# Three of a head's 256 table gathers done row by row from SyncE

**Profiler page.** How to read it: one execution, slowest core, us unless ns; L and a number is a source line. 1 busy time by engine, 2 the same in 40 slices (tenths; PEclk the granted TensorE clock), 3 DMA queues, 4 the chain that set the end, 5 groups by cost and what they waited for, 6 DMA issues and landing times. The chain is left out here.

```text
span 2901.8 us, 31873 instructions
## 1 busy us (share of the span) xinstructions
PE 1609.3 (55%) x7386; PEld 1237.6 (43%) x7386; DVE 2382.5 (82%) x8326; ACT 761.5 (26%) x1884; POOL 1962.0 (68%) x2064
## 2 busy tenths in 40 slices
PE   6847636564556445554555445554556455644545
PEld 6846624453344334442334334442344333533334
DVE  6678889999788888888888888887888878888873
ACT  5737511222122211221122112221122112221222
POOL 0001767777777777777777777777777777777774
PEclk9968855786667656785678657775677557765677
DMA  4200233333333333333333333333333333333332
GB/s 164 92 1 14 78 89 106 108 105 107 106 108 105 107 105 105 108 105 106 105 108 105 106 105 108 105 106 105 105 108 105 106 105 108 105 106 105 105 106 78
DMA packets 109528, 291.26 MB, mean 100 GB/s; under 512 B 34128, under 2 KB 41808, under 8 KB 107344
## 3 DMA queue, kind: packets, MB, share of 16 engines
q0 software_dynamic: 98304, 268.57, 32.2%
q1 hardware_dynamic: 10080, 20.97, 2.1%
q10 hardware_dynamic: 1008, 0.33, 0.0%
HBM read 288.69 MB, written 1.05 MB: 100 GB/s over the span
## 5 line engine op out<-in xcount | busy, mean ns | idle before, releaser
L282 POOL DMA_INDIRECT ring<-table,rows x2048 | 1954.4, 954 | 747.1 <-issue 587.3
L736 DVE SCALAR_TENSOR_TENSOR ps<-ring,wgt,ps 128x256 f32<-128x256 f32 x1792 | 865.8, 483 | 317.7 <-DMA ring<-table,rows 291.0
L1529 PE MATMUL ps<-ident,work 128*128 128x128 f32 x1088 | 261.3, 400 | 525.1 <-PEq L1522 525.1
L1529 PEld LDWEIGHTS ps<-ident,work 128*128 128x128 f32 x1088 | 201.1, 211 | 582.1 <-issue 582.1
L1543 PE MATMUL ps<-pts,work 128*128 128x128 f32 x2176 | 422.1, 361 | 35.3 <-PEq L1541 34.5
L1543 PEld LDWEIGHTS ps<-pts,work 128*128 128x128 f32 x2176 | 385.8, 268 | 83.5 <-issue 81.5
L1514 PE MATMUL ps<-work,qT 128*128 128x512 f32 (+3 forms) x576 | 311.3, 681 | 65.3 <-PEq L1511 65.3
L1249 ACT ACTIVATE pts<-ps 128x512 f32<-128x512 f32 (+2 forms) x320 | 168.7, 533 | 337.9 <-ACTq L1248 337.4
L1241 ACT ACTIVATE work<-ps,nmax 128x128 f32<-128x128 f32 (+15 forms) x128 | 149.4, 1167 | 317.6 <-ACTq L1239 317.6
L1506 PE MATMUL ps<-ident,work 128*128 128x128 f32 x128 | 46.9, 366 | 323.5 <-PEq L1504 323.3
L1514 PEld LDWEIGHTS ps<-work,qT 128*128 128x128 f32 x576 | 125.8, 240 | 196.8 <-issue 196.8
(11 more groups left out here) (234 smaller groups left out, 2696.6 us busy)
## 6 DMA issues: line engine op xcount, KB each, us to landing
ring<-table,rows POOLq DMA_INDIRECT x2048, 2.8
staged<-adj_in SPq DMA_DIRECT2D x16, 1024.0 KB, 4.8
xs<-x_in SPq DMA_DIRECT2D x4, 256.0 KB, 6.5
wpkq<-w_pkq SPq DMA_DIRECT2D x8, 128.0 KB
out<-xs SPq DMA_DIRECT2D x1, 832.0 KB, 4.4
keyd<-pk_keys SPq DMA_DIRECT2D x16, 32.0 KB
wo<-w_o SPq DMA_DIRECT2D x8, 64.0 KB, 2.2
out<-xs SPq DMA_DIRECT2D x1, 192.0 KB, 2.1
```

The lines of the kernel that those rows point to most:

```text
L282: nc.gpsimd.indirect_dma_start(ring[:, t % RING, k, :], None, table_d, bass.IndirectOffsetOnAxis(ap=rows[:, t % RING, k:k + 1], axis=0),). ...
L736: return v.scalar_tensor_tensor(out, row, w, acc_ps, ALU.mult, ALU.add)
L1529: ins = m.transpose(ps[:, 2 + (parity + b) % 2, j % 4 * P:(j % 4 + 1) * P], prob[:, t % 2, j * P:(j + 1) * P], ident[:, :])
```

**Timings so far.**

| | before |
|---|---|
| median of 3 runs | 2908.22 us (2904.25 to 3510.41) |
| profiled execution, its own time | 2903.76 us |
| span of the profile | 2901.8 us |
| GpSimd busy | 1962.0 us (68%), 2064 instructions |
| VectorE busy | 2382.5 us (82%) |
| TensorE busy | 1609.3 us (55%) |
| DMA, software queue (the gathers) | 98304 packets, 268.57 MB, 32.2% of 16 engines |
| DMA, SyncE's and ScalarE's queues | 11088 packets, 21.3 MB, 2.1% |

**Task.**

```python
q = (x @ Wq).reshape(b, n, HEADS, DIM) * DIM ** (-0.5)
kv_scores, indices = _pk(x, Wq_pk, pk_keys)        # the 16 best of 16,384 entries, for each row and head
ind = indices + offsets[None, None, :, None]       # + head * 16384
k = jnp.einsum('bnhk,bnhkd->bnhd', kv_scores, keys_table[ind])
v = jnp.einsum('bnhk,bnhkd->bnhd', kv_scores, values_table[ind])
sim = jnp.einsum('bihd,bjhd->bhij', q, k)
...
attn = jax.nn.softmax(sim, axis=-1)                # causal
out = jnp.einsum('bhij,bjhd->bhid', attn, v)
return out.transpose(0, 2, 1, 3).reshape(b, n, HEADS * DIM) @ Wo
```

**Modification.** For tiles 5, 9 and 14 of each head GpSimd issues only the first 15 gathers. For the sixteenth, SyncE waits until VectorE has written the row numbers and then, for each of the 128 partitions, reads the row number from SBUF into a register and starts a DMA of that one row. VectorE waits for these 128 transfers together with the last quarter of the tile, and for such a tile lets its row numbers settle before it raises the two semaphores.

```diff
@@ -41,6 +41,7 @@
 QUARTERS = 4
 QK = TOPK // QUARTERS
 AHEAD = 4
+ROW_TILES = (5, 9, 14)
 
 
 ROW_SLOTS = (3, 6)
@@ -200,7 +201,7 @@
         qp_full, qp_sb, sim_full, sim_sb, sim_free = sem("qp_full"), sem("qp_sb"), sem("sim_full"), sem("sim_sb"), sem("sim_free")
         best_ready, wexp_ready, rows_full = sem("best_ready"), sem("wexp_ready"), sem("rows_full")
         gathered = [[sem(f"gathered{i}_{q}") for q in range(QUARTERS)] for i in range(RING)]
-        slot_free = sem("slot_free")
+        slot_free, rows_found, rows_in = sem("slot_free"), sem("rows_found"), sem("rows_in")
         kv_full, kt_full, kt_sb = sem("kv_full"), sem("kt_full"), sem("kt_sb")
         s_full, nmax_full, prob_full = sem("s_full"), sem("nmax_full"), sem("prob_full")
         ot_full, ot_sb, proj_full, bank1_free = sem("ot_full"), sem("ot_sb"), sem("proj_full"), sem("bank1_free")
@@ -233,13 +234,28 @@
             sp.wait_ge(const_ok, 1)
             load_head(0)
             sp.dma_start(wo[:, :], wo_d[0]).then_inc(wo_in, 16)
+
+            def take_rows(t):
+
+                sp.wait_ge(rows_found, 1)
+                sp.sem_inc(rows_found, -1)
+                for p in range(P):
+                    r = sp.value_load(rows[p:p + 1, t % RING, TOPK - 1:TOPK], min_val=0, max_val=HEADS * NKV - 1)
+                    sp.dma_start(ring[p:p + 1, t % RING, TOPK - 1, :], table_d[bass.ds(r, 1), :]).then_inc(rows_in, 16)
+
+            take_rows(ROW_TILES[0])
+            take_rows(ROW_TILES[1])
             with sp.Fori(1, HEADS) as h:
                 sp.wait_ge(head_used, 1)
                 sp.sem_inc(head_used, -1)
                 load_head(h)
+                take_rows(ROW_TILES[2])
                 sp.wait_ge(wo_used, 1)
                 sp.sem_inc(wo_used, -1)
                 sp.dma_start(wo[:, :], wo_d[h]).then_inc(wo_in, 16)
+                take_rows(ROW_TILES[0])
+                take_rows(ROW_TILES[1])
+            take_rows(ROW_TILES[2])
             sp.wait_ge(out_ready, 1)
             o = out_d.rearrange("(t p) d -> p t d", p=P)
             sp.dma_start(o[:, 0:T - 3, :], xs[:, 0:T - 3, :]).then_inc(out_done, 16)
@@ -278,7 +294,7 @@
                 pool.sem_inc(rows_full, -1)
                 pool.wait_ge(slot_free, 1)
                 pool.sem_inc(slot_free, -1)
-                for k in range(TOPK):
+                for k in range(TOPK - (t in ROW_TILES)):
                     nc.gpsimd.indirect_dma_start(
                         ring[:, t % RING, k, :], None, table_d,
                         bass.IndirectOffsetOnAxis(ap=rows[:, t % RING, k:k + 1], axis=0),
@@ -716,7 +732,13 @@
                 v.tensor_reduce(rowf[:, :], pick[:, :, :], X, ALU.add).then_inc(dve_done, c.one())
 
             def look_up_5(t):
-                v.tensor_copy(rows[:, t % RING, :], rowf[:, :]).then_inc(rows_full, 1)
+                if t not in ROW_TILES:
+                    v.tensor_copy(rows[:, t % RING, :], rowf[:, :]).then_inc(rows_full, 1)
+                    return
+                v.tensor_copy(rows[:, t % RING, :], rowf[:, :]).then_inc(dve_done, c.one())
+                settle()
+                dve.sem_inc(rows_full, 1)
+                dve.sem_inc(rows_found, 1)
 
             def weigh_1(t):
 
@@ -756,7 +778,11 @@
                                        ALU.mult, ALU.add).then_inc(bank1_free, 1)
 
             def landed(h, t, q):
-                dve.wait_ge(gathered[t % RING][q], h * (16 * QK * (T // RING)) + 16 * QK * (t // RING + 1))
+                per = [16 * (QK - (q == QUARTERS - 1 and s in ROW_TILES)) for s in range(t % RING, T, RING)]
+                dve.wait_ge(gathered[t % RING][q], h * sum(per) + sum(per[:t // RING + 1]))
+                if q == QUARTERS - 1 and t in ROW_TILES:
+                    dve.wait_ge(rows_in, 16 * P)
+                    dve.sem_inc(rows_in, -16 * P)
 
             def sum_even(t, k):
 
```

**Effect.** Slower: a run takes 74.2% more time than it did.

The kernel became slower: 5063.61 us (median of 8 runs, 5053.5 to 5069.65) against 2908.73 us (median of 8 runs), a ratio of 1.742 (95% interval 1.739 to 1.744), 2,155 us more. One of the 8 runs of the kernel before fell in a slower state (3510.41 us) and is left out of the ratio.

A forecast was written before the change was run, and what follows sets the result against it. GpSimd's gathers were taken to bound the kernel; with SyncE's rows a head of 376 plus 71 us is 447 against 320.5, so eight heads add about 1,010 us, giving 3,930 us, range 3,250 to 4,950.

The forecast's parts named there:

- GpSimd's gathers bound the kernel, and 24 of them are worth 30 us: Where the change acts, sixteen gathers take 20.0 us and set VectorE's pitch; removing 24 at 1.25 us saves 30 us.
- a limit of 0.57 us a row: SyncE has 74 us from row numbers to last quarter, so a row could take at most 0.57 us.
- the three waits of a head add: Tile 9's row numbers come only when step 5 ends, so waits at 5, 9 and 14 add: 125 us each, 376 together.
- the steps outside run without GpSimd: Steps 10, 15, 0 and 1 of a head find GpSimd ahead and take VectorE's own 17.7 us each.
- The forecast's sum: Per tile 116 us of rows, 2.6 landing and 6.6 to the next numbers; three tiles plus 71 us make a 447 us head.
- the four other steps: Steps 10, 15, 0 and 1 of each head, at 17.7 us each, 71 us together.
- The sum's 2.6 us for landing: Time added to each row tile, after its 116 us of rows, for landing: 2.6 us.
- a row costs about 0.91 us: On SyncE, a register read plus an issue in series cost about 0.91 us a row, 116 us a tile.
- an issue of 0.61 us: One SyncE transfer issue per row, about 0.61 us, from plain issues standing 0.52 and 0.69 us apart.
- a register read of 0.30 us: SyncE's read of one row number, without a profile row, put at the 0.30 us between two gathers, as a floor.
- eight heads lose eight times what one loses: A head takes 447 us against 320.5, and eight heads add about 1,010 us to the kernel.
- Its upper end: The slow end of the predicted kernel time: 4,950 us, at 1.25 us a row.

**Why the prediction was right in direction and wrong in size.**

**Main cause.** SyncE takes 1.25 us for each of 128 rows in series, so the last row of tiles 5, 9 and 14 arrives 162.3 us after its row numbers are known, while VectorE comes for it after 60 us. VectorE stands about 101 us in each of 24 tiles, 2,422 us in all. The other engines stand with it, and because the numbers of tile 9 come out only once tile 5 is done, the waits add. Runs on both sides of the limit show it. With 48 of the 128 rows (59.8 us a tile) the kernel took 2878.18 us. With the 128 transfers left in and only the reads taken out it took 2875.87 us, and with the reads alone 2908.79 us: at 0.30 and 0.56 us a row each half fits by itself, and the pair does not. With the full work for one tile a head it took 3460.28 us.

**That GpSimd's gathers bound the kernel, and 24 of them are worth 30 us: right.** The kernel with fixed rows gained 32 us on 2907.63 and the one with 48 rows 29 us; in both SyncE kept up.

**That the rows do not fit, with a limit of 0.57 us a row: right, as far as it was tested.** Reads alone, at 0.56 us a row, cost nothing (2908.79 us). Eight reads ahead of eight transfers, at 1.02 us a row, cost 1,387 us over the 2912.27 us that the kernel before took beside it. No run lies between, so the limit itself is not located. At 0.56 us a row VectorE already stood up to 12 us for SyncE in such a tile. That was free, because a head with these waits lasted 311.2 us, less than the 320 us that GpSimd's gathers need.

**That the three waits of a head add, and the steps outside run without GpSimd: right.** With one tile a head left to SyncE, the steps behind the wait took 16.9 and 17.2 us, where GpSimd's pace is 20.0. The forecast's sum with the measured 1.25 us gives 3 x (160 + 2.6 + 6.6) + 71 = 579 us a head, and a head took 582.6. What is left is in the four other steps, put at 71 us, which took 582.6 - 3 x (162.3 + 6.3) = 77. In 3.4 us of that VectorE waits for the first key scores of the new head. The sum's 2.6 us for landing stood in no row that the forecast named. In the tile shown (issues from 2159.1 to 2319.0 us), VectorE went on 1.1 us after the last issue, and 1.3 us, left out of the sum, passed from the row numbers to the first issue. The two errors nearly cancel.

**That a row costs about 0.91 us: this step failed.** It summed an issue of 0.61 us, taken from the loads of a head's weights (32 to 128 KB each), and a register read of 0.30 us, borrowed from the gap between two gathers. A row took 1.25 us, and that alone is 3 x 128 x 0.34 x 8 = 1,044 us of the 1,134 us between the forecast 3,930 and the measured 5,064. The split was wrong as well, in both terms, and the errors went opposite ways: the issue was put too high and the read too low. Issues of fixed rows alone came 0.30 us apart and reads alone 0.56. The pair has two parts that neither shows alone. A read right after an issue takes 0.50 us and not 0.27 (the kernel that alternated reads with fixed rows ran at 1.08 us a row; eight reads ahead of eight transfers brought the read back to 271 ns and the kernel from 5,064 to 4,299 us), and an address held in a register adds 0.17 (1.25 against 1.08), in part as two more instructions of 42 and 29 ns. So 0.56 + 0.30 + 0.22 + 0.17 = 1.25. Why the read waits behind an issue was not tried further.

Of the register loads that the runtime puts around a kernel the Trainium skill says in "Runtime: NRT & Kernel Launch", section "Instruction fetch mechanics", that one costs about 200 ns per register and is a round trip. For this read from SBUF, the same instruction by name, the traces have 269 ns behind another read, 496 ns behind an issue, and a pitch of 0.56 us with the register work that follows it. With that page's 200 ns in place of the 0.30 us a row would be 0.81 us, an estimate still further below the 1.25 that was measured; the measurement decides.

**That eight heads lose eight times what one loses: slightly off.** The forecast took eight heads of 320.5 us for before, 2,564 us. VectorE's sums there begin at 374.8 us, not near 600, and find gathers that were issued from 275 us on, during the layer ahead; the eight heads took 2,500 us. In the changed kernel SyncE's rows set the pace from the first head on, and the eight heads took 4,656 us (377.9 to 5033.4). One head lost 582.6 - 320.5 = 262.1 us, eight times that is 2,097, and the kernel lost 2,155.

**Range.** Its upper end stood for 1.25 us a row, the cost that was measured, and still lay 114 us under the result. The forecast's own sum gives 4,973 us at 1.25 us a row, 23 more than the 4,950 it stated. The other 91 are 4 us a head, 32 in all, and 59 from the head start.

**What to carry to other kernels.**

When work moves to a sequencer that looks idle, price the whole chain of its instructions for one item, with register work and gaps, and multiply by the items. Then set that against the time from when the data are known to when they are wanted: here 160 us against 74 at GpSimd's pace. A price borrowed from another kind of instruction is a guess, and two parts priced alone need not add up to the pair: here 0.86 us against 1.25.

An engine that already waits for another can wait some of that time for a third at no cost. Beyond that each wait is paid in full, and waits add where the next piece of work is handed out only after the last wait ends.

If register reads and issues must share a sequencer, batch the reads: eight together took 18% off a row here, and it was still not enough.

**What the runs showed of the hardware.**

- A register read from SBUF on SyncE took 269 ns in a row of reads and 496 ns behind a DMA issue (495 where no transfer used the register).
- Issues of a 1 KB row from SyncE came 0.30 us apart with fixed addresses and 0.48 us apart with addresses in registers. The issue itself is 0.23 to 0.26 us in the trace, and the rest is gaps and, for an address in a register, two register instructions. "DMA: Bandwidth & Descriptors" of the Trainium skill, section "Anatomy of one DMA — SWDGE (gpsimd) path", puts the sequencer's dispatch at about 50 ns; for these issues of SyncE, on another path than that table's, the traces have about five times that.
- 3072 one-row transfers, each with its own completion, beside 2024 gathers slowed nothing that the trace can show. With fixed rows, issued 0.30 us apart, a gather took 956 ns (954 before) and a sum 483 (483 before).
